# One edge table, one-hots stored by column, and a GCN weight used as plain fp32

**Profile.** The page is one execution under the profiler, slowest core; times in us unless marked ns, Lnnn a source line. Parts: engine busy times, 40 slices in busy tenths (PEclk is TensorE's granted clock), DMA queues, the critical chain, the costliest instruction groups (busy, mean ns, idle before and its releaser), DMA issues.

```text
span 232.2 us, 2502 instructions; the slowest of 8 cores (210.8 to 232.2 us)
## 1 busy us (share of the span) xinstructions
PE 171.5 (74%) x869; PEld 132.3 (57%) x869; DVE 148.4 (64%) x278; ACT 98.3 (42%) x151; POOL 102.6 (44%) x91
## 2 busy tenths in 40 slices
PE   0069599998988931997860419747999299997995
PEld 0035255566877930876740319635787188875885
DVE  0099996726796862384870996521675894599693
ACT  2069980014753414342741405511366044777600
POOL 2019970855487573438578950000122702535610
PEclk9999959999999997697996555995899979999999
DMA  6996000369466475235566200000296029977000
GB/s 38 142 320 246 0 3 0 85 160 301 181 157 188 112 201 162 70 81 176 143 194 210 85 0 3 3 4 4 62 425 240 0 68 392 342 294 258 5 3 11
DMA packets 8489, 31.15 MB, mean 134 GB/s; under 512 B 2377, under 2 KB 2642, under 8 KB 6546
## 3 DMA queue, kind: packets, MB, share of 16 engines
q1 hardware_dynamic: 3440, 18.32, 23.5%
q0 software_dynamic: 3600, 11.80, 18.2%
q10 hardware_dynamic: 1426, 0.75, 2.2%
HBM read 30.80 MB, written 0.07 MB: 133 GB/s over the span
## 4 chain that ended last, share of the span: by engine, by line
PE 49%; DVE 28%; issue 9%; DMA 4%; ACT 4%; another core or an unknown queue 3%; POOL 1%; SPq 0%; DVEq 0%; ACTq 0%
DVE w_lo L806 8%; PE bank L1254 8%; PE bank L1293 8%; PE bank L1255 8%; PE bank L1256 8%; DVE raw L827 5%; PE bank L1264 5%; DMA silu<-in_nodes 4%; PE bank L1504 3%; DVE z L1165 2%; PE bank L1524 2%; DVE w_lo L800 2%; ACT w_hi L550 2%; PE bank L1513 1%
## 5 line engine op out<-in xcount | busy, mean ns | idle before, releaser
L431 POOL TENSOR_TENSOR w_lo<-raw,w_hi 128x2048 fp32r<-128x2048 f32 x7 | 32.0, 4581 | 23.7 <-ACT w_hi L550 23.7
L1293 PE MATMUL bank<-raw 128*128 128x256 bf16 x112 | 27.0, 409 | 17.1 <-DVE raw L827 17.1
L466 POOL DMA_INDIRECT pair_raw<-in_w,w_rows x22 | 25.5, 1160 | 26.4 <-DVE w_lo L812 11.9
L550 ACT ACTIVATE w_hi<-raw 128x2048 fp32r<-128x2048 f32 (+1 forms) x16 | 29.8, 1863 | 7.5 <-PE bank L1566 3.4
L806 DVE TENSOR_TENSOR w_lo<-pair_raw,w_hi 128x1024 fp32r<-128x1024 f32 x12 | 23.3, 1948 | 11.6 <-issue 8.9
L423 POOL TENSOR_TENSOR rstd<-var_eps,minus_half 128x1 f32<-128x1 f32 x7 | 5.3, 760 | 57.1 <-DVE var_eps L789 57.1
L1293 PEld LDWEIGHTS bank<-raw 128*128 128x128 bf16 x112 | 13.0, 119 | 29.3 <-DVE raw L827 18.1
L800 DVE TENSOR_TENSOR w_lo<-raw,w_hi 128x2048 fp32r<-128x2048 f32 (+1 forms) x9 | 23.3, 2607 | 2.2 <-ACT w_hi L550 2.2
L827 DVE TENSOR_TENSOR raw<-edges_b,nodes_b 128x2048 bf16<-128x2048 bf16 x14 | 21.4, 1568 | 0.1
L1254 PE MATMUL bank<-w_hi,zT_hi 128*128 128x512 f32 (+1 forms) x48 | 19.8, 413 | 0.0
L1264 PE MATMUL bank<-gates_hi 128*128 128x512 f32 x67 | 19.4, 442 | 0.0
(11 more groups left out here) (286 smaller groups left out, 410.1 us busy)
## 6 DMA issues: line engine op xcount, KB each, us to landing
raw<-in_units SPq DMA_DIRECT2D x8, 1024.0 KB, 7.8
raw<-in_outs SPq DMA_DIRECT2D x4, 1024.0 KB, 5.2
raw<-in_gcn_w SPq DMA_DIRECT2D x1, 1024.0 KB, 15.4
raw<-in_sage_r SPq DMA_DIRECT2D x1, 1024.0 KB, 14.3
raw<-in_sage_l SPq DMA_DIRECT2D x1, 1024.0 KB, 8.3
pair_raw<-in_shared SPq DMA_DIRECT2D x1, 768.0 KB, 16.9
pair_raw<-in_w,w_rows POOLq DMA_INDIRECT x33
x<-in_x SPq DMA_DIRECT2D x1, 512.0 KB, 12.2
```

What stands on the lines that cost most here:

```text
L431: nc.gpsimd.tensor_tensor(w_lo[slot][:, 0:width], raw[s % RAW_SLOTS][:, 0:width], w_hi[slot][:, 0:width].bitcast(F32), ALU.subtract).then_ ...
L466: nc.gpsimd.indirect_dma_start(out=pair_raw[slot][:, e * W13:(e + 1) * W13], out_offset=None, in_=w13_in, in_offset=bass.IndirectOffsetOnA ...
L550: nc.scalar.activation(w_hi[w_slot(s)][:, 0:width], raw[s % RAW_SLOTS][:, 0:width], ACT.Copy).then_inc(slab_hi, 1)
L1293: last = nc.tensor.matmul(gate_ps[t][:, 0:TOKENS], columns[:, 0, t * P:(t + 1) * P, j], columns[:, 1, :, j], start=start and j == 0, stop= ...
```

**Starting point.**

| what | before |
|---|---|
| TensorE busy | 171.5 us (74%) |
| VectorE busy | 148.4 us (64%) |
| ScalarE busy | 98.3 us (42%) |
| GpSimd busy | 102.6 us (44%) |
| VectorE one-hot groups (L827) | 14, mean 1568 ns, undisturbed 1.22 us |
| low tiles on VectorE (L817) | 2 in 1.27 us |
| norms on VectorE (L787 to L794) | from 14.86 to 16.87 us and 1.16 us |
| ranking on VectorE (L849 to L859) | from 32.02 to 34.22 us |
| fp32r product of 512 columns (L1264) | 16 in 3.68 us |
| plain fp32 products of 128 columns (L1577) | 8 products, recorded as 16, in 2.05 us |
| node table on its way (L376) | 10.4 us |
| x on its way (L377) | 12.2 us |

**Reference program.**

```python
adj = jnp.zeros((256, 256)).at[src, dst].set(1.0)      # 8192 edges, 256 nodes
adj = adj.at[dst, src].set(1.0) + jnp.eye(256)
dinv = 1.0 / jnp.sqrt(jnp.sum(adj, axis=1))
adj = adj * dinv[:, None] * dinv[None, :]
x = x + adj @ (layernorm(x) @ L0_gnn_weight) + L0_gnn_bias
...   # routed FFN: 64 experts, top 6, 2 shared
...   # SAGE: needs the count of edges per (src, dst) and the in-degree
...   # second FFN: shared and 8 experts
```

**Modification.** The edges, grouped by four columns, and the node numbers come in one table with one DMA; x comes by ScalarE's queue. The one-hots are stored with the nodes innermost; to compare, each edge value is held twice in a row. ScalarE makes three groups, VectorE 13. The GCN weight and the transposed activations are multiplied as fp32 as they are, so their rounding and subtraction are gone. The SAGE_R slab is loaded after ScalarE's groups have been counted, since two of them lie in its buffer.

```diff
-POOL_SLABS = (GCN_SLAB, SAGE_R_SLAB, SAGE_L_SLAB, IN_SLAB + 2, IN_SLAB + 5, EXPERT_OUT_SLAB, EXPERT_OUT_SLAB + 3)
+WHOLE_SLABS = (GCN_SLAB,)
+POOL_SLABS = (SAGE_R_SLAB, SAGE_L_SLAB, IN_SLAB + 2, IN_SLAB + 5, EXPERT_OUT_SLAB, EXPERT_OUT_SLAB + 3)
...
-ACT_GROUPS = 2
+ACT_GROUPS = 3
...
-        nodes_b = sb("nodes_b", [P, TOKENS, HOT_COLS], BF16)
+        edges_i = sb("edges_i", [P, EDGES_W + TOKENS], I32)
+        nodes_b = sb("nodes_b", [P, TOKENS], BF16)
+        edges_b = sb("edges_b", [P, HOT_GROUPS, 2 * HOT_COLS, 2], BF16)
...
-            sp.dma_start(edges_i[:, 0, :], src_in.rearrange("(p j) -> p j", p=P)).then_inc(edges_in, 16)
-            sp.dma_start(nodes, nodes_in.partition_broadcast(P)).then_inc(nodes_in_s, 16)
-            sp.dma_start(x[:], x_in.rearrange("(t p) f -> p t f", p=P)).then_inc(x_in_s, 16)
+            sp.dma_start(edges_i[:], edges_in_t).then_inc(edges_in, 16)
...
+            sp.wait_ge(act_hot_used, ACT_GROUPS)
             load(SAGE_R_SLAB)
...
-            low_slab(GCN_SLAB)
...
-            act.dma_start(edges_i[:, 1, :], dst_in.rearrange("(p j) -> p j", p=P)).then_inc(edges_in, 16)
+            act.dma_start(x[:], x_in.rearrange("(t p) f -> p t f", p=P)).then_inc(x_in_s, 16)
...
-                        last = nc.scalar.activation(hot_act[n][:, e, :, j], nodes_b[:, :, 0], ACT.Abs,
-                                                    bias=edges_f[:, e, col:col + 1], scale=-1.0)
+                        last = nc.scalar.activation(hot_act[n][:, e, j, :], nodes_b[:], ACT.Abs,
+                                                    bias=edges_f[:, n, e, j:j + 1], scale=-1.0)
...
             distances(0)
-            high_slab(GCN_SLAB)
-            for t in range(TILES):
-                split_tile(0, t)
             act_hot_group(0)
+            for t in range(TILES):
+                act.wait_ge(transposed, t + 1)
+                nc.scalar.activation(tile_of(zT_whole, t), misc[t][:].rearrange("p (c n) -> p c n", c=CHUNKS),
+                                     ACT.Copy).then_inc(zT_whole_done, 1)
+            for n in range(1, ACT_GROUPS):
+                distances(n)
+                act_hot_group(n)
...
             def hot_group(group, b):
+                pairs = [P, 2 * HOT_COLS, TOKENS // 2, 2]
                 nc.vector.tensor_tensor(
-                    hot[b],
-                    edges_b[:, :, group * HOT_COLS:(group + 1) * HOT_COLS].unsqueeze(2).to_broadcast([P, 2, TOKENS, HOT_COLS]),
-                    nodes_b[:].unsqueeze(1).to_broadcast([P, 2, TOKENS, HOT_COLS]), ALU.is_equal).then_inc(hot_ready, 1)
+                    hot[b].rearrange("p e j (m d) -> p (e j) m d", d=2),
+                    edges_b[:, group].unsqueeze(2).to_broadcast(pairs),
+                    nodes_b[:].rearrange("p (m d) -> p m d", d=2).unsqueeze(1).to_broadcast(pairs),
+                    ALU.is_equal).then_inc(hot_ready, 1)
...
-                if group == HOT_BUFS + 1:
-                    for t in range(TILES):
-                        low_tile(t, t + 1)
-                elif group == HOT_BUFS + 4:
+                if group == HOT_BUFS + 4:
                     rank_experts()
...
+            def dense_whole(dest, left, s, t, chunks=range(CHUNKS)):
+                for c in chunks:
+                    last = nc.tensor.matmul(dest[:], left[:, c, t * P:(t + 1) * P],
+                                            raw[s % RAW_SLOTS][:, c * FEATURES:(c + 1) * FEATURES],
+                                            start=c == 0, stop=c == CHUNKS - 1)
+                return last
...
-                        last = nc.tensor.matmul(gate_ps[t][:, 0:TOKENS], columns[:, 0, t * P:(t + 1) * P, j],
-                                                columns[:, 1, :, j], start=start and j == 0,
+                        last = nc.tensor.matmul(gate_ps[t][:, 0:TOKENS], columns[:, 0, j, t * P:(t + 1) * P],
+                                                columns[:, 1, j, :], start=start and j == 0,
...
-            dense_tile(y[0], activ, GCN_SLAB, 0, chunks=range(len(early_dense), CHUNKS)).then_inc(u_ps_ready, 1)
+                if DVE_GROUPS - 5 <= group < DVE_GROUPS - 1:
+
+                    if group == DVE_GROUPS - 5:
+                        pe.wait_ge(zT_whole_done, TILES)
+                        pe.wait_ge(slab_in[GCN_SLAB], 16)
+                    last = dense_whole(y[0], zT_whole, GCN_SLAB, 0, chunks=[group - (DVE_GROUPS - 5)])
+            last.then_inc(u_ps_ready, 1)
...
-            dense_tile(y[1], activ, GCN_SLAB, 1).then_inc(gcn_used, 1)
+            dense_whole(y[1], zT_whole, GCN_SLAB, 1).then_inc(gcn_used, 1)
```

More of the change, by code:

```diff
@@ L82 @@
 HOT_GROUPS = EDGE_COLS // HOT_COLS
-ACT_GROUPS = 2
+ACT_GROUPS = 3
 DVE_GROUPS = HOT_GROUPS - ACT_GROUPS
 BIG = 1e30
+EDGES_W = 2 * EDGE_COLS
 def slab_width(s):
@@ L112, in pair_in_value, with build @@
     return 3 * 16 * (p // PAIR_RAW + (p % PAIR_RAW != 0))
-def build(nc, x_in, src_in, dst_in, nodes_in, gcn_w_in, gcn_b_in, shared_in, w13_in, w2_in, gates_in, gate_bias_in,
+def build(nc, x_in, edges_in_t, gcn_w_in, gcn_b_in, shared_in, w13_in, w2_in, gates_in, gate_bias_in,
           sage_r_in, sage_l_in, sage_b_in, ln_scale_in, ln_bias_in, units_in, shared_out_in, outs_in, out_bias_in,
@@ L149, in build @@
         silu = [sb(f"silu{i}", [P, TOKENS]) for i in range(2)]
-        nodes = silu[0][:].bitcast(I32)
-        nodes_b = sb("nodes_b", [P, TOKENS, HOT_COLS], BF16)
[L153 to L156, removed]
+        edges_i = sb("edges_i", [P, EDGES_W + TOKENS], I32)
+        nodes_b = sb("nodes_b", [P, TOKENS], BF16)
+        edges_b = sb("edges_b", [P, HOT_GROUPS, 2 * HOT_COLS, 2], BF16)
+        fold = edges_i[:, 0:LIGHT].bitcast(F32)
+        tokens_before = edges_i[:, LIGHT:LIGHT + P // 2].bitcast(BF16)
+        tokens_before_f = edges_i[:, 2 * LIGHT:2 * LIGHT + P].bitcast(F32)
         iota_i = sb("iota_i", [P, P], I32)
@@ L184, in build @@
         minus_half = sb("minus_half", [P, TILES])
-        edges_i = sb("edges_i", [P, 2, EDGE_COLS], I32)
-        edges_b = sb("edges_b", [P, 2, EDGE_COLS], BF16)
-        edges_f = sb("edges_f", [P, 2, ACT_GROUPS * HOT_COLS])
+        edges_f = sb("edges_f", [P, ACT_GROUPS, 2, HOT_COLS])
         hot_slots = (2, 3)
-        hot = [raw[slot][:].bitcast(BF16).rearrange("p (b e n j) -> p b e n j", e=2, n=TOKENS, j=HOT_COLS)[:, b]
+        hot = [raw[slot][:].bitcast(BF16).rearrange("p (b e j n) -> p b e j n", e=2, n=TOKENS, j=HOT_COLS)[:, b]
                for slot in hot_slots for b in range(HOT_BUFS // len(hot_slots))]
@@ L205, in build @@
         resid = sb("resid", [P, TILES, FEATURES])
-        hot_act = [sb("hot_act", [P, 2, TOKENS, HOT_COLS], BF16),
-                   resid[:].rearrange("p t f -> p (t f)").bitcast(BF16).rearrange("p (e n j) -> p e n j", e=2, j=HOT_COLS)]
+        act_hot_slot = raw[SAGE_R_SLAB]
+        hot_act = [a.bitcast(BF16).rearrange("p (e j n) -> p e j n", e=2, j=HOT_COLS)
+                   for a in (act_hot_slot[:, 0:SLAB_W // 2], act_hot_slot[:, SLAB_W // 2:],
+                             resid[:].rearrange("p t f -> p (t f)"))]
         z = sb("z", [P, TILES, FEATURES])
@@ L210, in build @@
         zT_lo = sb("zT_lo", [P, CHUNKS, TOKENS], F32R)
+        zT_whole = sb("zT_whole", [P, CHUNKS, TOKENS])
         aggT_hi = sb("aggT_hi", [P, CHUNKS, TOKENS], F32R)
@@ L286, in build @@
         shared_ps, expert_ps = y[0], (y[1], gate_ps[0])
-        edges_in, x_in_s, consts_in, nodes_in_s = sem("edges_in"), sem("x_in"), sem("consts_in"), sem("nodes_in")
+        edges_in, x_in_s, consts_in = sem("edges_in"), sem("x_in"), sem("consts_in")
         bias_in = sem("bias_in")
@@ L304, in build @@
         affine_in, scaled = sem("affine_in"), sem("scaled")
-        nodes_b_done = sem("nodes_b_done")
+        nodes_b_done, edges_b_done = sem("nodes_b_done"), sem("edges_b_done")
+        zT_whole_done = sem("zT_whole_done")
         hot_ready, hot_used = sem("hot_ready"), sem("hot_used")
@@ L347, in slab_used, with high_made @@
             return (hid_up_ready if up else hid_gate_ready), n + 1
+        def high_made(s):
+            return slab_hi, len([i for i in range(s + 1) if i not in WHOLE_SLABS])
         def low_made(s):
@@ L352, in low_made, with raw_used @@
                 return pool_slab_lo, POOL_SLABS.index(s) + 1
-            return slab_lo, len([i for i in range(s + 1) if i not in POOL_SLABS])
+            return slab_lo, len([i for i in range(s + 1) if i not in POOL_SLABS + WHOLE_SLABS])
+        def raw_used(s):
+            return (gcn_used, 1) if s == GCN_SLAB else low_made(s)
         def tile_of(a, t):
@@ L394, in _ @@
             for s in range(RAW_SLOTS, SLABS):
-                sp.wait_ge(*low_made(s - RAW_SLOTS))
+                sp.wait_ge(*raw_used(s - RAW_SLOTS))
                 if s == GCN_SLAB + RAW_SLOTS:
@@ L428, in low_slab @@
             def low_slab(s):
-                pool.wait_ge(slab_hi, s + 1)
+                pool.wait_ge(*high_made(s))
```

(77 more changed lines are left out.)

**Predicted.** The prediction took the count stage to bound everything later, paced by TensorE after 29 us and by ScalarE after the change. 229.7 - 12 (stage gain) + 0.7 (fp32 GCN product) is 218.4 us, taken as 218; range 210 to 225 us.

**After the run.** The kernel now needs 5.3% less time.

The kernel took 219.0 us (median of 5 runs, 216.14 to 224.07) for 229.74 us before; the ratio is 0.947 with a 95% interval of 0.931 to 0.962. In some executions the cores of one die run longer at a lower granted clock, and the ratio is that of the others alone. The profiled execution took 216.14 us, its slowest core spanning 214.4 us (the cores 199.8 to 214.4 us; core 5, for core 1 before).

A forecast was written before the change was run, and what follows sets the result against it.

The forecast's parts named there:

- A product with stride one takes near 135 ns instead of 241: Count stage, TensorE: one-hots stored with stride one bring products near 135 ns, 17 us in place of 31 us for 16 groups.
- ScalarE becomes the limit: Count stage: ScalarE's three groups take 20.5 us plus 1.1 us of copies; third ready near 35 us, stage ends near 37 us.
- The early table helps little: Kernel start: ScalarE can't start much earlier than 13 us, since its DMA issues last until 12.8 us.
- GpSimd's subtraction for the GCN weight held VectorE up: Count stage before 29 us: a VectorE one-hot runs from 23.8 past 28 us, exactly beside GpSimd's 4.6 us subtraction.
- The GCN product as plain fp32 costs 0.7 us more: Behind the count stage, second tile: plain fp32 costs about 3.5 us for 2.8 us, so 0.7 us go back.
- The rest should move with the counts: After the count stage: the rest is a chain of waits that should move with the counts, 12 us earlier.
- The feared loss of VectorE's fast rate with inner runs of two: VectorE's one-hots: strongest way to no gain, 2.3 us for 1.2, adding 14 us to its stage; time near 230 us.

**Why the prediction came out near, and which of its steps were wrong.**

The main cause of the gain: TensorE stopped reading its one-hots with a step of four bf16 elements. Eight products of 256 columns take 1.04 us instead of 1.93 us, and the last one-hot is counted 16.5 us earlier in the mean of the cores (46.7 to 30.2 us). With the strided storage alone put back into the new kernel it took 228.38 us (224.22 to 232.24) instead of 219.0 us (216.14 to 224.07), beside 230.38 us for the old kernel: 9.4 of the 10.7 us hang on it. It needs the other parts: in the old kernel, stride one alone gave nothing that shows above the spread of the runs (229.53 us, 224.47 to 233.39, beside 229.35 us). TensorE then waited 5.8 us for VectorE after its first product, and of the 7.2 us gained in the stage only 2.3 us reached the router's logits. The gains of the parts therefore don't add.

The forecast of 218 us, for 219.0 us measured, had two errors that cancel, which is luck: it took 12 us from the count stage, which gave 16.5, and it let all of it reach the end, where only 9.9 us reached the router's logits.

- A product with stride one takes near 135 ns instead of 241: right. Eight take 1.05 us, 131 ns each, at the full granted clock, and with the stride put back alone 2.00 us at the same clock. The Trainium skill's page "SBUF — State Buffer", section "Door 1: The DMA port swizzle", says that reads stay at full bandwidth with two or more hits per 16-byte line. The old step of four bf16 is 8 bytes and has two; for TensorE's operands the trace differs, 2.00 us instead of 1.05 us for eight products at granted clock 1.00, and the measurement decides.
- ScalarE becomes the limit, with its third group ready near 35 us and the stage ending near 37 us: wrong. The step took 4.9 us for eight distances and a start at 13 us from the old kernel. With contiguous reads and stores eight take 3.3 us, ScalarE's DMA issues end at 8.2 us, and the third group was ready at 24.8 us and waited for TensorE. The end was set by VectorE, which was busy with one-hots and the ranking of the experts from 11.1 to 22.2 us (but for 0.29 us of waiting for GpSimd), and by TensorE's queue behind it: the last product starts at 30.2 us.
- The early table helps little (it was judged by ScalarE's start): wrong. With the separate tables and the old place of x put back alone the stage ended 5.5 us later and the kernel took 223.86 us, 4.9 us more.
- GpSimd's subtraction for the GCN weight held VectorE up: right, though it was given no price. Put into the new kernel it moved the stage's end by 5.0 us and the time to 222.73 us. It stretched whichever VectorE operation met it: a bf16 one-hot to 5.5 us in the old kernel, a 128x64 fp32 operation from 0.28 to 3.62 us here. The Trainium skill's page "SBUF — State Buffer", section "Who interferes with whom", says that a VectorE instruction with two SBUF inputs contends with a GpSimd instruction that reads SBUF. The trace agrees: VectorE's 3.62 us beside GpSimd's 3.59 us.
- The GCN product as plain fp32 costs 0.7 us more: near. The second tile's takes 3.6 us where the 12 fp32r products covered 3.05 us (51.16 to 54.21 us), 0.55 us more; from the last count product to the aggregation 5.6 us became 5.9 us.
- The rest should move with the counts: wrong, the largest miss. The GCN aggregation came 16.2 us earlier, but the router's logits only 9.9 us. TensorE sat idle 5.25 us ahead of the router's twelve products (mean of the cores, 0.13 us in the old kernel), and since its granted clock had fallen to 0.50 by then, these products covered 2.88 us instead of 1.66 us: 6.3 us in all. The cause is the order of the loads. The old kernel requested one weight slab of the SAGE layer at 7.9 us and the next two slabs at 49.6 and 50.0 us, when the weights of the second pair of routed experts (pair 2) were nearly all requested (46.2 to 49.9 us). The new one requests the three slabs of 1 MB at 29.7 to 31 us, and most of pair 2's weights behind them (30.6 to 34.5 us). These land at 48 us, and ScalarE makes the router's activations only behind them. With ScalarE's rounding of the slabs moved behind that work the kernel took 218.64 us; with the slab loads held back as well until pair 2 had landed, pair 2 was rounded at 38.4 us, the logits came at 48.5 us instead of 54.5 us, and the kernel took 215.4 us. So the slab loads on the way of the expert weights cost 3.2 us of the end.
- The feared loss of VectorE's fast rate with inner runs of two did not come: a one-hot takes 1.22 us (median 1217 ns, 1224 ns in the old kernel).

Open: what the third ScalarE group and the GCN product in plain fp32 are worth by themselves was not tried, nor which of TensorE's two operands makes the strided product slow, nor why 5 to 6 us at the logits are worth 3.2 to 3.6 us in the time.

**What to carry to other kernels.**

Read a TensorE product's time per column and compare it with another group of the same profile: 241 ns for 256 bf16 columns, as long as 512 of fp32r, was the sign of a bad layout. When a stage is to end earlier, list what starts at its end, loads above all, and ask what these then collide with; a gain counts only where the next in-order engine isn't waiting for something that does not move with it. A wait of TensorE can cost more than its length: here 5.25 us of it made the next twelve products 1.2 us longer. Test a part by taking it out of the whole as well as by adding it alone: here the two gave 9.4 us and nothing that shows.

**What the runs showed of the hardware that was not expected.**

- VectorE and GpSimd block each other both ways. GpSimd's `earlier` took 0.47 us in the old kernel beside other work, and 2.38 us beside bf16 one-hots; the ranking waited 0.29 us for it.
- The clock shown and the products' times differ at the start. The first 16 contiguous products cover 3.59 us (225 ns each) from 5.8 to 9.4 us, where the profile shows a granted clock of 1.00; later ones at 1.00 take 123 to 131 ns. With GpSimd's subtraction added, eight took 1.89 us (236 ns) after an idle 4.3 us, with 0.50 shown. The strided products of the old kernel took 241 ns at either level (16 in 3.86 us at 0.50, from 29.35 us, and 16 in 3.85 us at 1.00, from 39.49 us).
- A 1 KB row broadcast to 128 partitions landed at 7.5 us on one core and 11.6 us on another in the old kernel, behind edge tables that had landed in about 2 us; 192 KB in one plain load had landed at 3.9 us in the new one.
- ScalarE too pays for a step of four bf16, which its reads and its stores both had: 4.9 us for eight activations of 256 elements, 3.3 us with stride one in both.
